# Last tile's pair products in two steps, with the features numbered anew

## The diff under test

The features get new numbers: the four tables gathered last are features 0 to 3, the dense vector is 4, the other gathered tables follow, the one-hot tables come last. Pairs with one of the first four are one block of 104 rows (26 by 4) in k-tile 0; the other blocks are laid out anew, still nine. In the last tile, the products among the other 23 features (22 by 22 of them) come first, as soon as three of the four batches are in `featT`; the last batch is transposed after chunk 1 of them. Then 128 thin products give the pairs of the four features with all others, each with a 26-column weight and 4 moving columns, into one bank; ScalarE and VectorE copy two quarters of it each, and two DMAs (GpSimd's and ScalarE's queues) bring it into k-tile 0. The k-tiles are used in the order 1, 2, 0. VectorE splits the last group's first tile before it does layer 2's output of the group before, and its second tile before the sum of that output. The rows of `W_top1` are reordered on the host to match.

```diff
 BATCHES_AT = [SLOTS * sum(len(sizes) for sizes in BATCHES[:q]) for q in range(GROUPS + 1)]
-BLOCK = 3
+N_LAST = PER_BANK
+DENSE = N_LAST
+FEATURE_TABLES = GATHERED_TABLES[-N_LAST:] + [None] + GATHERED_TABLES[:-N_LAST] + ONEHOT_TABLES
 PAIR_KT = 3
-BLOCKS = [(0, 0, 0), (12, 0, 78), (24, 0, 120),
-          (3, 1, 0), (15, 1, 69), (18, 1, 102),
-          (6, 2, 0), (9, 2, 60), (21, 2, 111)]
-KT_BLOCKS = [[m for m in BLOCKS if m[1] == kt] for kt in range(PAIR_KT)]
-BLOCKS.sort()
-KT_ROWS = [127, 126, 126, 128]
+BLOCKS = [(0, N_LAST, 0, 0), (19, 3, 0, 104),
+          (4, 3, 1, 0), (7, 3, 1, 66), (24, 2, 1, 123),
+          (10, 3, 2, 0), (13, 3, 2, 48), (16, 3, 2, 87), (22, 2, 2, 117)]
+KT_BLOCKS = [[m for m in BLOCKS if m[2] == kt] for kt in range(PAIR_KT)]
...
@@ -85,14 +89,20 @@
 N_MOVES = len(BLOCKS)
-def block_size(f):
-    return min(BLOCK, PAIR_G - f), PAIR_G - f
+EARLY_G = PAIR_G - N_LAST
+LAST_KTS = [1, 2, 0]
+LAST_MOVES = [2, 2, 3]
 def pair_row(f, g):
-    place = [0] + [t + 1 for t in TABLE_ORDER]
+    place = [0 if t is None else t + 1 for t in FEATURE_TABLES]
     i, j = sorted((place[f], place[g + 1]))
     return i * (2 * FEATURES - i - 1) // 2 + j - i - 1
+def batch_feature(q, i):
+    return 0 if i == len(BATCHES[q]) - 1 else DENSE + 1 + i * PER_BANK
...
         featT = sb("featT", [128, SLOTS * GMM * HALVES, FEATURES, PER_HALF])
         gram = sb("gram", [GRAM_ROWS, SLOTS, PER_HALF, PAIR_G, GMM])
         with ExitStack() as ctx2:
-            last_gram = under("last_gram", [PAIR_G, PAIR_G, TILE])
+            last_gram = under("last_gram", [EARLY_G, EARLY_G, TILE])
+            late_gram = under("late_gram", [PAIR_G, N_LAST, TILE])
         table_high = sb("table_high", [OH_PARTS, N_ONEHOT, OH_ROWS * DIM], fp32r)
...
             n = batch_at(q, b, i)
             k = BATCH_SIZES[n]
             src = ps_t[n % 2][:, 0:k * TILE]
-            return features(1 + i * PER_BANK, k, b), src.rearrange("d (f m i) -> d f m i", f=k, i=PER_HALF)
+            return features(batch_feature(q, i), k, b), src.rearrange("d (f m i) -> d f m i", f=k, i=PER_HALF)
         def tile_cols(b):
...
         def last_gram_copy(c, s):
             at = s * GMM + c * CHUNK
-            src = ps_g[c % 2][s * LAST_ROWS:s * LAST_ROWS + PAIR_G, :, 0:PAIR_G]
+            src = ps_g[c % 2][s * LAST_ROWS:s * LAST_ROWS + EARLY_G, :, 0:EARLY_G]
             return last_gram[:, :, at:at + CHUNK], src.rearrange("f k g -> f g k")
+        def late_gram_copy(j):
+            src = late_bank[j * LAST_ROWS:j * LAST_ROWS + PAIR_G, :, :]
+            return late_gram[:, :, j * GMM:(j + 1) * GMM], src.rearrange("g k f -> g f k")
         def stored_block(q, b, j):
...
             first, i = j // PER_HALF * ROWS, j % PER_HALF
             return scratch[q % 2, :, :, at:at + GMM], gram[first + i:first + GRAM_M:PER_HALF, b, i, :, :]
-        def packed_block(q, cols, f, kt, row):
-            n, g = block_size(f)
-            return x1[row:row + n * g, kt, cols], scratch[q % 2, f:f + n, f:PAIR_G, cols]
-        def last_block(f, kt, row):
-            n, g = block_size(f)
-            return x1[row:row + n * g, kt, tile_cols(1)], last_gram[f:f + n, f:PAIR_G, :]
+        def packed_block(q, cols, f, n, kt, row):
+            g = PAIR_G - f
+            src = scratch[q % 2, f:f + n, f:PAIR_G, cols]
+            return x1[row:row + n * g, kt, cols], src if f > 0 else src.rearrange("f k s -> k f s")
+        def last_block(f, n, kt, row):
+            g, at = PAIR_G - f, f - N_LAST
+            return x1[row:row + n * g, kt, tile_cols(1)], last_gram[at:at + n, at:EARLY_G, :]
+        def late_block(half):
+            n = PAIR_G // 2
+            g = slice(half * n, (half + 1) * n)
+            return x1[half * n * N_LAST:(half + 1) * n * N_LAST, 0, tile_cols(1)], late_gram[g, :, :]
         def h_bank(m):
             return ps_m[m % 2][:, 0:GCOLS]
         last_h1_banks = [ps[:, 0:GCOLS] for ps in ps_t + ps_m]
+        late_bank = ps_p[0][:, 0:GMM * N_LAST].rearrange("p (k f) -> p k f", f=N_LAST)
         last_h2_banks = [ps_p[m][:, 0:GCOLS] for m in range(M2)]
         last_y_banks = [ps_g[b][:, 0, 0:2] for b in range(SLOTS)]
...
@@ -439,9 +465,8 @@
             sp.wait_ge(last_gram_copied[0], CHUNKS)
             sp.wait_ge(last_gram_copied[1], CHUNKS)
-            for kt, move in ((0, KT_BLOCKS[0][1]), (0, KT_BLOCKS[0][2]), (1, KT_BLOCKS[1][1]), (2, KT_BLOCKS[2][2])):
-                sp.dma_start(*last_block(*move)).then_inc(last_x1_packed[1][kt], 16)
+            for move in (KT_BLOCKS[1][0], KT_BLOCKS[2][1], KT_BLOCKS[2][2], KT_BLOCKS[0][1]):
+                sp.dma_start(*last_block(*move)).then_inc(last_x1_packed[1][move[2]], 16)
             sp.wait_ge(y_copied, LAST)
             sp.dma_start(out_v, y[:, :]).then_inc(out_stored, 16)
...
@@ -479,8 +504,11 @@
             pool.wait_ge(last_gram_copied[0], CHUNKS)
             pool.wait_ge(last_gram_copied[1], CHUNKS)
-            for kt in range(PAIR_KT):
-                pool.dma_start(*last_block(*KT_BLOCKS[kt][0])).then_inc(last_x1_pool[kt], 16)
+            for move in (KT_BLOCKS[1][1], KT_BLOCKS[2][0]):
+                pool.dma_start(*last_block(*move)).then_inc(last_x1_pool[move[2]], 16)
+            pool.wait_ge(late_gram_copied[0], 1)
+            pool.wait_ge(late_gram_copied[1], 1)
+            pool.dma_start(*late_block(0)).then_inc(last_x1_pool[0], 16)
         @block.tensor
         def _(pe):
...
@@ -563,13 +591,24 @@
             def last_gram_products(c):
                 for k in range(CHUNK):
                     for j in range(PACK):
                         m, i = (GMM + c * CHUNK + k) * HALVES + j // PER_HALF, j % PER_HALF
+                        rows = slice(j * LAST_ROWS, j * LAST_ROWS + EARLY_G)
+                        last = nc.tensor.matmul(ps_g[c % 2][rows, k, 0:EARLY_G], featT[:, m, N_LAST:PAIR_G, i],
+                                                featT[:, m, N_LAST + 1:FEATURES, i], start=True, stop=True)
+                return last
+            def late_gram_products():
+                for k in range(GMM):
+                    for j in range(PACK):
+                        m, i = (GMM + k) * HALVES + j // PER_HALF, j % PER_HALF
                         rows = slice(j * LAST_ROWS, j * LAST_ROWS + PAIR_G)
-                        last = nc.tensor.matmul(ps_g[c % 2][rows, k, 0:PAIR_G], featT[:, m, 0:PAIR_G, i],
-                                                featT[:, m, 1:FEATURES, i], start=True, stop=True)
-                return last
+                        last = nc.tensor.matmul(late_bank[rows, k, :], featT[:, m, 1:FEATURES, i],
+                                                featT[:, m, 0:N_LAST, i], start=True, stop=True)
+                last.then_inc(late_gram_made, 1)
             def gram_chunk(q, b, c):
                 n = (SLOTS * q + b) * CHUNKS + c
...
@@ -616,7 +655,7 @@
                 for m in range(M1):
                     layer1(q - 1, m)
-                    if m >= M1 - 2:
+                    if m == M1 - 2 or m == M1 - 1 and q < LAST:
                         transpose_batch(q, 1, m)
...
@@ -649,8 +688,8 @@
                         pe.wait_ge(h2_copied, M2 * (LAST - 1) + m - 1)
                     w = slice(m * 128, (m + 1) * 128)
                     last = split_products(last_h1_banks[m], w1_high[0:n, kt, w], w1_low[0:n, kt, w],
-                                          x1_high[0:n, kt, :], x1_low[0:n, kt, :], kt == PAIR_KT, kt == PAIR_KT - 1)
-                    if kt == PAIR_KT - 1:
+                                          x1_high[0:n, kt, :], x1_low[0:n, kt, :], kt == PAIR_KT, kt == LAST_KTS[-1])
+                    if kt == LAST_KTS[-1]:
                         last.then_inc(last_h1_made, 1)
...
@@ -713,19 +752,26 @@
             first_tile(LAST)
             x1_ready(LAST - 1)
             layer1_and_transposes(LAST)
-            features_ready(LAST, 1)
+            n = batch_at(LAST, 1, len(BATCHES[LAST]) - 1)
+            for bank in range(2):
+                pe.wait_ge(bank_copied[bank], bank_uses(bank, n))
             for c in range(CHUNKS):
                 last_gram_chunk(c)
+                if c == 1:
+                    transpose_batch(LAST, 1, len(BATCHES[LAST]) - 1)
+            features_ready(LAST, 1)
+            late_gram_products()
             layer2(LAST - 1)
             pe.wait_ge(dense_high, GROUPS)
             pe.wait_ge(dense_low, GROUPS)
             last_layer1(PAIR_KT)
-            for kt in range(PAIR_KT):
-                pe.wait_ge(last_x1_high, 1 + kt + 1)
-                pe.wait_ge(last_x1_low, 1 + kt + 1)
+            for i, kt in enumerate(LAST_KTS):
+                pe.wait_ge(last_x1_high, 1 + i + 1)
+                pe.wait_ge(last_x1_low, 1 + i + 1)
                 last_layer1(kt)
             pe.wait_ge(last_gram_copied[0], CHUNKS)
             pe.wait_ge(last_gram_copied[1], CHUNKS)
...
@@ -878,26 +924,32 @@
             for m in range(M1):
                 split_h1(LAST - 1, m)
```

(54 more changed lines are left out.)

## What the kernel has to compute

```python
e = jnp.stack([tbl_0[ids[:, 0]], ..., tbl_25[ids[:, 25]]], axis=1)
combined = jnp.concatenate([dense[:, None, :], e], axis=1)        # 2048 x 27 x 128
z = jnp.einsum('bfd,bgd->bfg', combined, combined)[:, iu, ju]     # pairs f < g
h = jnp.concatenate([z.reshape(2048, -1), dense], axis=1)         # 351 + 128 = 479
h = jnp.maximum(h @ W_top1 + b_top1, 0.0)                         # 512
h = jnp.maximum(h @ W_top2 + b_top2, 0.0)                         # 256
return h @ W_top3
```

## Baseline

| what | value |
|---|---|
| time, median of 3 | 351.84 us |
| profiled execution | 352.23 us, span 350.4 us |
| TensorE busy | 324.2 us (93%) |
| VectorE busy | 246.7 us (70%) |
| GpSimd busy | 247.6 us (71%) |
| ScalarE busy | 140.1 us (40%) |
| last gather (GpSimd) issued | 324.05 us |
| last batch of transposes starts | 325.64 us |
| last output DMA starts | 348.55 us |

### One profiled run, no edit

How to read it: one execution, slowest core, us unless ns; L and a number is a source line. 1 busy time by engine, 2 the same in 40 slices (tenths; PEclk the granted TensorE clock), 3 DMA queues, 4 the chain that set the end, 5 groups by cost and what they waited for, 6 DMA issues and landing times.

```text
span 350.4 us, 9992 instructions
## 1 busy us (share of the span) xinstructions
PE 324.2 (93%) x4346; PEld 311.2 (89%) x4346; DVE 246.7 (70%) x214; ACT 140.1 (40%) x278; POOL 247.6 (71%) x269
## 2 busy tenths in 40 slices
PE   6968899998999989998999989998999989999577
PEld 5857898988999989988999989998999989999576
DVE  7799979973798557973499547984499636943432
ACT  2578765462423332352414423243413424243312
POOL 5777777777777777777777777777777777777220
PEclk9999999999999999999999999999999999999699
DMA  5999555544446435444355444364354444324110
GB/s 180 239 257 305 201 95 110 141 161 93 90 107 199 101 77 103 134 159 94 72 118 163 135 88 95 98 204 94 71 109 128 164 91 103 97 54 94 34 24 2
DMA packets 59906, 42.78 MB, mean 122 GB/s; under 512 B 47437, under 2 KB 52168, under 8 KB 59863
## 3 DMA queue, kind: packets, MB, share of 16 engines
q1 hardware_dynamic: 50514, 24.99, 27.4%
q0 software_dynamic: 8560, 16.97, 19.9%
q10 hardware_dynamic: 789, 0.18, 0.3%
HBM read 36.72 MB, written 5.20 MB: 120 GB/s over the span
## 4 chain that ended last, share of the span: by engine, by line
PE 44%; POOL 31%; issue 13%; DMA 9%; SPq 2%; ACT 1%; DVE 1%; ACTq 0%; DVEq 0%; POOLq 0%
POOL emb L469 31%; PE ps_p L517 26%; PE gram_banks L559 7%; DMA emb<-in_tbl_dram,ids_all 4%; PE ps_t L533 3%; DMA table_raw<-in_tbl_dram 3%; SPq L385 2%; PE ps_m L592 2%; PE ps_m L590 2%; PE ps_m L591 2%; DMA x<-last_gram 1%; PE gram_banks L570 1%; DVE last_gram L776 1%; ACT featT L935 0%; PE ps_m L490 0%
## 5 line engine op out<-in xcount | busy, mean ns | idle before, releaser
L469 POOL DMA_INDIRECT emb<-in_tbl_dram,ids_all x256 | 243.0, 949 | 79.5 <-issue 73.8
L760 DVE TENSOR_TENSOR onehot_own<-ids_by_table,ps_m 128x2048 fp32r<-128x2048 int32 x49 | 110.3, 2281 | 19.3 <-PE ps_p L517 17.0
L517 PE MATMUL ps_p<-onehot_own,table_high 125*128 125x256 f32 x432 | 105.9, 287 | 4.0 <-issue 1.7
L517 PE MATMUL ps_p<-onehot_own,table_low 125*128 125x256 f32 x432 | 102.9, 279 | 0.0
L517 PEld LDWEIGHTS ps_p<-onehot_own,table_high 125*128 125x128 f32 x432 | 81.2, 188 | 5.6 <-issue 2.3
L517 PEld LDWEIGHTS ps_p<-onehot_own,table_low 125*128 125x128 f32 x432 | 81.3, 188 | 0.0
L935 ACT ACTIVATE featT<-ps_p 128x512 f32<-128x512 f32 x40 | 26.3, 659 | 76.1 <-PE ps_p L517 76.1
L760 DVE TENSOR_TENSOR onehot_shared<-ids_by_table,ps_m 128x2048 fp32r<-128x2048 int32 x21 | 47.9, 2281 | 10.9 <-ACT h L1027 10.9
L559 PEld LDWEIGHTS gram_banks<-featT 128*52 128x52 f32 x1920 | 48.8, 128 | 4.3 <-issue 3.2
L559 PE MATMUL gram_banks<-featT 128*52 128x52 f32 x1920 | 50.6, 213 | 1.5 <-ACT featT L935 0.8
L517 PE MATMUL ps_p<-onehot_shared,table_high 125*128 125x256 f32 x192 | 47.0, 285 | 1.9 <-issue 1.8
(11 more groups left out here) (86 smaller groups left out, 373.6 us busy)
## 6 DMA issues: line engine op xcount, KB each, us to landing
ids_by_table<-in_ids_t_dram SPq DMA_DIRECT2D x7, 896.0 KB
gram_dram<-gram SPq DMA_DIRECT2D x60, 84.5 KB
table_raw<-in_tbl_dram SPq DMA_DIRECT2D x10, 448.0 KB
emb<-in_tbl_dram,ids_all POOLq DMA_INDIRECT x256
ids_by_table<-in_ids_t_dram SPq DMA_DIRECT2D x7, 384.0 KB, 3.8
w_raw<-in_W_top_dram SPq DMA_DIRECT2D x1, 1024.0 KB, 22.8
x<-in_dense_t_dram SPq DMA_DIRECT2D x7, 128.0 KB
x<-gram_dram SPq DMA_DIRECT2D x7, 78.0 KB
```

Of the source, the lines that this page charges most:

```text
L469: pool.indirect_dma_start(out=emb[:, slot, k, :], out_offset=None, in_=tables[GATHERED_TABLES[f]][:, :], in_offset=bass.IndirectOffsetOnAx ...
L517: last = nc.tensor.matmul(onehot_rows(q, i, 1), part[:, table, dims], rows[:, k, :], start=(k == 0 and part is table_high), stop=(k == OH_ ...
L760: nc.vector.tensor_tensor(onehots[onehot_place(q, i)], ids_at.unsqueeze(1).to_broadcast(shape), rows_at.unsqueeze(2).to_broadcast(shape), ...
```

## A guess before measuring

One chain at the end was taken to set the time: last batch, transposes, gram, copies, DMAs into x1, first layer. Earlier layer 2 (1.2), the wait gone (1.0) and clock (0.5) summed to 2.7 us: 349.1 us, range 347.5 to 351.0.

## Measured

The edit cost 1.5% of the run time.

The changed kernel takes 357.88 us (median of 4 runs, 356.26 to 358.45) against 352.04 us before, so it is 5.8 us slower by the medians. The ratio over all runs of both is 1.0149, 95% interval 1.0097 to 1.0201: slower, clear of the noise. The profiled execution took 357.33 us, span 355.4 us, which is 5.0 us over the span before.

A forecast was written before the change was run, and what follows sets the result against it.

The forecast's parts named there:

- The early products start when layer 1 ends, ahead of the last batch: Last tile's gram: the batch before the last is in featT at 323.95, so they can start at 324.34, 2.8 us sooner.
- VectorE's copies bound the late products, which start at 327.8 us: Last tile: copies take 0.39 us each, first two chunks copied by about 327.1, last batch's copy ends at about 327.8.
- The thin products cost 2.2 us, with one wait of 1.05 us without a releaser: After the last batch: 256 records, at most 3.5 us; TensorE free for layer 2 at 331.0 against 332.24, 1.2 us gained.
- The early DMAs leave at 329.3 us, the late ones land at 336.5, ahead of need, and the 1.01 us wait before the first pair k-tile goes: Into x1: early ones land by 333.9, late ones before k-tile 0 is wanted at about 338.5, saving 1.01 us.
- The granted clock comes back sooner, worth 0.5 us: TensorE's clock was 0.50 during the gram; with TensorE fed from 324.3 on, part comes back, 0.5 us.
- The strongest way to the other side: End of kernel: thin products 1.3 us more, two more gaps 2.1, half clock 2.8, giving 355.8 us; slower: chance 0.06.

## Review

### Why the prediction was wrong

The prediction said 2.7 us faster, 349.1 us; the kernel became 5.8 us slower, 357.88 us. The main cause is the supply of instructions to TensorE. At the end of the kernel its instructions are so short that it uses up a block of 256 (128 matmul records and their weight loads) in 1.4 to 1.9 us, but the next block starts only 3.4 to 3.9 us after the one before: the trace shows one 16 KB packet of instructions a block, which starts only 1.1 us or more after TensorE entered the block ahead. The 128 thin products are 512 instructions, two blocks, on the path that sets the time. With 4, 64 and 128 of them the changed kernel took 349.8, 354.0 and 357.9 us; of the 7.7 us between the profiles with 4 and 128, 5.0 us is layer 2's later start, 0.7 us a wait inside it, and the other 2.0 us lies in a stretch where the clock stayed at half for longer. Added alone to the kernel before they cost 9.5 us (361.5 against 352.0 us).

- **The early products start when layer 1 ends, ahead of the last batch.** Right: they started at 323.67 us, and the last batch was still transposed at 325.28 us.
- **VectorE's copies bound the late products, which start at 327.8 us.** Nearly right in time (328.11 us), wrong in what bound them: VectorE's copy of the last batch ended at 327.13 us, and TensorE had just spent 0.85 us in a wait for instructions ahead of chunks 2 and 3.
- **The thin products cost 2.2 us, with one wait of 1.05 us without a releaser.** This is the step that failed. They lasted 7.6 us, 3.8 us of their own (13 to 15 ns a record at half clock) and 3.8 us in two waits. The prediction took the wait of 1.05 us for a gap of fixed size, and let one such gap stay. That wait, and one of 0.81 us in layer 2, were what was left of a period of 3.4 to 3.9 us after a block's work was done, and so they grow where the work shrinks and come again with every block. That few moving columns help little was right: with 22 instead of 4 columns the kernel took 356.88 us, no longer than 357.88 us.
- **The early DMAs leave at 329.3 us, the late ones land at 336.5, ahead of need, and the 1.01 us wait before the first pair k-tile goes.** The early ones left from 329.2 us. The late ones landed only by 339.07 us, since the thin products ended late, but their k-tile was wanted well behind 344 us; the wait did go, and in the variant with 4 thin products as well.
- **The granted clock comes back sooner, worth 0.5 us.** Wrong in sign. It was 0.50 (the 1.2 GHz level) from 335.66 to 343.90 us, and the 36 products of layer 2 and the dense k-tile took 8.6 us, 0.7 us of it a wait, where a variant with nearly all thin products replaced by products of 512 columns took 4.5 us for the same 36 at full clock. TensorE had been idle in the waits of 2.01 and 1.83 us just ahead. The Trainium skill, page "TensorE: Matmul & The Clock Gate", section "What's actually happening", describes half rate as the state that activity lifts; here it was lifted behind the wide products and stayed behind the thin ones.
- **The strongest way to the other side** (thin products of 3.5 us, two more waits, half clock through layer 2 and the dense k-tile, 355.8 us) is in kind what happened. It was 2.1 us short of the time, chiefly as the waits were priced at 1.05 us each, and the two within the thin products were 2.01 and 1.83 us.

The new order by itself does not cost time: with 124 of the 128 thin products left out, everything else as changed, the kernel took 349.79 us, 0.7% less than before. That kernel leaves out most of the late pairs, so it shows at best what the order could give, and not a gain that was reached.

### What to carry to other kernels

Ahead of splitting small products into more and smaller ones, count TensorE's instructions in the stretch: where matmul and load together last less than about 27 ns on average (3.4 us over 128), time goes by the number of instructions here, some 4 us for each 256 added, of which about 3 us was the supply and the rest the clock. Idle time put down to issue at regular counts of records is a sign of it, and its next size is the period less the work, not its last size. Behind such waits the clock has to be read as well: here it stayed at half and nearly doubled the cost of the wide products that followed.

### What the runs showed of the hardware

- In all these kernels the starts of blocks behind a wait were 3.3 to 4.0 us apart on TensorE, although the packet that brings a block takes only 0.9 to 1.2 us; the distance did not shrink with less work in a block (1.4 us of work: 3.40 us) nor with other work put in (layer 2 and thin products in one block: 4.0 us). The page "Advanced Engine Details and Errata" of the Trainium skill, section "ISA Cache", gives two cache lines of 256 instructions; the times of the packets here agree with a next block fetched only once the current one is entered (1.1 to 1.5 us after its start), but no run here varied the number of lines.
- Products with 26-column weights took 13 to 15 ns a record at half clock, with 4 or with 22 moving columns (1.65 us for 123, 1.69 us for 123), but 19 ns in one block of the kernel before plus the thin products (2.45 us for 128). At full clock those with 4 moving columns took 9.5 to 10 ns (1.22 us for 128, with layer 2 ahead of them), and those of 22 by 22 took 10 ns (1.25 us for 122).
- How long the clock stays at half varied widely between much the same kernels, with one profile of each: it was full again 8.3 us after layer 2's start in the changed kernel and with 64 thin products, 3.6 us after it with 4, and 2.3 us after it with all 128 at 22 columns. The changed kernel's times lie between 356.26 and 358.45 us; whether the clock makes that spread was not tested.
